# Transposing the weighted LoRA activations on VectorE and through memory instead of on TensorE, in a fused HGRN attention and LoRA-expert kernel

### What is the reference?

```python
x = x + attn(layernorm(x));  x = x + ffn(layernorm(x))

def attn(x):
    i_raw, f_raw, g = x @ Wi, x @ Wf, x @ Wg
    i = silu(i_raw) * sigmoid(-f_raw)
    a = sigmoid(f_raw)
    o = scan(o[t] = a[t] * o[t-1] + i[t])
    return (o * rsqrt(mean(o * o) + EPS) * g_norm_weight * silu(g)) @ Wo

def ffn(x):                          # E = 8 experts of rank R = 16
    out = x @ W.T
    probs = softmax(x @ gate_w.T)
    topk_w, topk_idx = top_k(probs, 2)
    wmat = (topk_w / sum(topk_w)) @ onehot(topk_idx) * 16
    h = x @ A                        # per expert and rank: 128 columns
    hw = h * wmat                    # the weighted LoRA activations
    return out + hw @ B
```

### Which lines change?

For all blocks but the last, TensorE's transposes of hw are gone. VectorE writes hw grouped by 32 ranks and transposes each 32 x 32 square in place of its own, into the tile h; ScalarE's queue stores the result to memory (`hw_rows`), and four loads, two from SyncE's queue and two from ScalarE's, bring it back as strips with the ranks on partitions, over hw. ScalarE and VectorE take the high and low parts from there, VectorE now behind its partial sums of the attention's squares. SyncE issues the loads between the store of the next block's norm statistics and their broadcast. TensorE computes the W halves of all four tiles first and then the LoRA sums tile by tile, each in two column pieces. The order of VectorE's final sums and of the next block's norm changes with it, and each tile of `attention_out` waits for the final sum of that tile's bank. In the last block, which keeps TensorE's transposes, the first W half moves ahead of the transposes of tile 2, the fourth ahead of the LoRA sums, and the last tile's LoRA sum, final sum and store go in two column pieces, in two banks.

```diff
         def bank_wo(n):
-            return tp[0] if n == NT - 1 else main[(n + 2) % 3]
+            return bank_e2(n)
+
+        def last_banks():
+            return [bank[QF], bank[QI], bank_e2(0), bank_e2(1)]
...
+        hw_flat = hw[:, :, :].rearrange("p n e -> p (n e)")
+        hw_squares = h[:, :, :].rearrange("p n e -> p (n e)")[:, 0:NT * ER]
+        def by_quad(hwT):
+            return hwT[:, :].rearrange("p (n q t) -> p q n t", q=NSQ, n=NT)
+        def hw_strip(r):
+            return hw_flat[r * SQ:(r + 1) * SQ].rearrange("p (q t) -> p q t", q=NSQ), hw_rows[:, r, :].rearrange("(q e) t -> e q t", e=SQ)
...
                 if nxt is not None:
+                    store_stats(nxt)
+                if prev is not None:
+                    hw_load(prev)           # SyncE: wait for the store, load strips 0 and 1
+                if nxt is not None:
                     broadcast_stats(nxt)
                 if prev is not None:
                     store_out(prev)
             flow(step)
-            store_out(LAST)
+            store_out(LAST, NT - 1)
+            for i, cols in enumerate((slice(0, HALF), slice(HALF, D))):
+                sp.wait_ge(s_ob, NT * NBLK + i)
+                sp.dma_start(out[LAST.par, LAST.tb * TOK + (NT - 1) * P:LAST.tb * TOK + NT * P, cols],
+                             x1[:, NT - 1, cols]).then_inc(s_out[1], 16)
...
+            def hw_store(b):                # ScalarE
+                act.wait_ge(s_hwsq, b.j + 1)
+                act.dma_start(hw_rows.rearrange("p r t -> p (r t)"), hw_squares).then_inc(s_hwrow, 16)
+            def hw_load(b):
+                act.wait_ge(s_hwrow, 16 * (b.j + 1))
+                for r in range(2, NSQ):
+                    dst, src = hw_strip(r)
+                    act.dma_start(dst, src).then_inc(s_hwraw, 16)
             def hw_hi(b):
...
+                    act.wait_ge(s_hwraw, NSQ * 16 * (b.j + 1))
+                    nc.scalar.activation(by_quad(hwT_h), hw_flat.rearrange("p (q n t) -> p q n t", q=NSQ, n=NT),
+                                         ACT.Copy).then_inc(s_hwhi, 1)
...
                     put(now, c)
+                    if c == 3:
+                        hw_store(prev)
...
                     output_gate(now, c)
                     if c == 3:
-                        hw_hi(prev)
+                        hw_load(prev)
...
+                hw_hi(prev)
                 if nxt is not None:
                     for k in range(2):
                         t1_hi(now, nxt, k)
-                act.wait_ge(s_hw, prev.j + 1)
...
+                if b is not LAST:           # VectorE, behind the product that writes hw
+                    dve.wait_ge(s_hw, b.j + 1)
+                    nc.vector.transpose(hw_squares, hw_flat).then_inc(s_hwsq, 1)
...
                     scan(now, c)
-                    if c == 3:
-                        hw_lo(prev)
...
                 squares_transposed(now)
                 partial_sums(now)
-                for n in range(NT):
-                    if nxt is not None and n % 2 == 0:
-                        norm1_centre(nxt, n // 2)
-                    final(prev, n, bank_e2(n))
-                    if nxt is not None and n % 2 == 0:
-                        norm1_apply(nxt, n // 2)
-                    if n == 2:
-                        mean_square(now)
-                        if nxt is not None:
-                            t1_lo(nxt, 0)
+                hw_lo(prev)
                 if nxt is not None:
+                    norm1_centre(nxt, 0)
+                final(prev, 0, bank_e2(0))
+                if nxt is not None:
+                    norm1_apply(nxt, 0)
+                final(prev, 1, bank_e2(1))
+                if nxt is not None:
+                    norm1_centre(nxt, 1)
+                mean_square(now)
+                final(prev, 2, bank_e2(2))
+                if nxt is not None:
+                    norm1_apply(nxt, 1)
+                final(prev, 3, bank_e2(3))
+                if nxt is not None:
+                    t1_lo(nxt, 0)
                     t1_lo(nxt, 1)
...
-            for n, src in enumerate((bank_e2(0), bank_e2(1), bank[0], bank[1])):
-                final(LAST, n, src)
+            for n in range(NT - 1):
+                final(LAST, n, last_banks()[n])
+            for i, (src, cols) in enumerate(((bank_e2(1), slice(0, HALF)), (main[0], slice(HALF, D)))):
+                dve.wait_ge(s_e2, NT * NBLK + i)
+                nc.vector.tensor_tensor(x1[:, NT - 1, cols], src[:, cols], x1[:, NT - 1, cols],
+                                        ALU.add).then_inc(s_ob, 1)
...
             def expert_second(b):
-                for n in range(2):
-                    pe.wait_ge(s_x1w, NT * b.j + n + 2)
+                for n in range(NT):
+                    pe.wait_ge(s_x1w, NT * b.j + min(n + 2, NT))
                     w_half(bank_e2(n), n, True)
                 pe.wait_ge(s_hwlo, b.j + 1)
-                for n in range(2):
+                for n in range(NT):
                     w_then_lora(bank_e2(n), n)
-                for n in range(2, NT):
-                    lora(bank_e2(n), n, slice(0, D), True, False)
-                    w_half(bank_e2(n), n, False).then_inc(s_e2, 1)
...
             def attention_out(b, n):
...
-                pe.wait_ge(s_ob, NT * (b.j - 1) + (2, 3, 3, 4)[n])
+                pe.wait_ge(s_ob, NT * (b.j - 1) + n + 1)
...
                 if prev is not None:
-                    lora_transposes(prev)
                     expert_second(prev)
...
+            dst = last_banks()
             expert_first(LAST, 0)
+            w_half(dst[0], 0, True)
             norm2_transposes(LAST, 2)
             expert_first(LAST, 1)
             norm2_transposes(LAST, 3)
             expert_first(LAST, 2)
             expert_first(LAST, 3)
-
-            dst = [bank_e2(0), bank_e2(1), bank[0], bank[1]]
+            w_half(dst[1], 1, True)
             pe.wait_ge(s_x1w, NT * LAST.j + 3)
-            w_half(dst[0], 0, True)
-            w_half(dst[1], 1, True)
+            w_half(dst[2], 2, True)
             lora_transposes(LAST)
-            w_half(dst[2], 2, True)
+            w_half(dst[3], 3, True)
             pe.wait_ge(s_hwlo, NBLK)
-            for n in range(3):
+            for n in range(NT - 1):
                 w_then_lora(dst[n], n)
-            w_half(dst[3], 3, True)
-            w_then_lora(dst[3], 3)
+            lora(dst[3], 3, slice(0, HALF), False, True).then_inc(s_e2, 1)
+            lora(main[0], 3, slice(HALF, D), True, True).then_inc(s_e2, 1)
```

More of the change, by code:

```diff
@@ L60, in hgrn_lora_moe @@
     stats_row = nc.dram_tensor("stats_row", [2 * NT, P], F32).ap()
+    hw_rows = nc.dram_tensor("hw_rows", [P, NSQ, P], F32).ap()
     ctx = ExitStack()
@@ L200, in hgrn_lora_moe @@
         s_oT, s_part = sem("osum_transposed"), sem("osq_part_ready")
+        s_hwsq, s_hwrow, s_hwraw = sem("hw_squares_transposed"), sem("hw_rows_stored"), sem("hw_transposed")
         s_t1lo, s_t2lo, s_hwlo = sem("t1_lo"), sem("t2_lo"), sem("hw_lo")
@@ L278, in load_xT, with store_stats @@
                 sp.dma_start(xT[:, :, :], xT_v[b.par, b.tb]).then_inc(s_xT, 16)
-            def broadcast_stats(b):
+            def store_stats(b):
                 sp.wait_ge(s_stT, b.j)
@@ L284, in broadcast_stats @@
                     sp.dma_start(stats_row[:, q * SQ:(q + 1) * SQ], stats1T[q * SQ:q * SQ + 2 * NT, :]).then_inc(s_row, 16)
+            def hw_load(b):
+                sp.wait_ge(s_hwrow, 16 * (b.j + 1))
+                for r in range(2):
+                    dst, src = hw_strip(r)
+                    sp.dma_start(dst, src).then_inc(s_hwraw, 16)
+            def broadcast_stats(b):
                 sp.wait_ge(s_row, NSQ * 16 * b.j)
@@ L287, in broadcast_stats, with store_out @@
                              stats_row.rearrange("c t -> (c t)").partition_broadcast(P)).then_inc(s_bc, 16)
-            def store_out(b):
-                for n in range(NT):
+            def store_out(b, tiles=NT):
+                for n in range(tiles):
                     sp.wait_ge(s_ob, NT * b.j + n + 1)
@@ L331, in _ @@
             flow(step)
-            store_out(LAST)
+            store_out(LAST, NT - 1)
[3 more added lines that the diff above has]
+                             x1[:, NT - 1, cols]).then_inc(s_out[1], 16)
             for i in range(2):
-                sp.wait_ge(s_out[i], NBLK * NT // 2 * 16)
+                sp.wait_ge(s_out[i], (NBLK * NT // 2 + i) * 16)
         @block.gpsimd
@@ L512, in routing_weights, with hw_load @@
                 nc.scalar.activation(topw[:, :, 1], gap[:, :], ACT.Sigmoid, scale=-1.0).then_inc(s_topw, 1)
-            def hw_hi(b):
-                act.wait_ge(s_hwt, b.j + 1)
-                nc.scalar.activation(hwT_h[:, :], tp[0][:, :], ACT.Copy).then_inc(s_hwhi, 1)
+            def hw_store(b):
+                act.wait_ge(s_hwsq, b.j + 1)
```

(41 more changed lines are left out.)

### What did one profiled run look like?

One profiled execution on the slowest core, in us unless ns is written; L12 is line 12 of the kernel. 1 busy time (PEld: TensorE's weight loads), 2 busy tenths in 40 slices (PEclk: granted clock), 3 DMA queues, 4 the chain that ended last, 5 costly groups with the idle time before them and its releaser, 6 DMA issues.

```text
span 520.6 us, 7251 instructions
## 1 busy us (share of the span) xinstructions
PE 514.5 (99%) x2598; PEld 440.9 (85%) x2598; DVE 416.4 (80%) x795; ACT 281.9 (54%) x620; POOL 57.4 (11%) x71
## 2 busy tenths in 40 slices
PE   8999999999999999999999999999999999999997
PEld 7888789888898888998888988889888888898887
DVE  7988898698778985899758996689966898778573
ACT  4885245514994159921798209972199613963020
POOL 3211310012000210002100030001200012000110
PEclk9999999999999999999999999999999999999999
DMA  7831040123101240011400214002130120000202
GB/s 262 290 136 42 0 162 0 42 81 119 44 1 41 82 161 1 1 63 62 161 0 2 82 41 161 1 11 93 47 137 1 41 82 0 1 1 2 81 1 81
DMA packets 15796, 34.07 MB, mean 65 GB/s; under 512 B 1680, under 2 KB 1680, under 8 KB 15632
## 3 DMA queue, kind: packets, MB, share of 16 engines
q1 hardware_dynamic: 15760, 33.61, 17.9%
HBM read 25.18 MB, written 8.42 MB: 65 GB/s over the span
## 4 chain that ended last, share of the span: by engine, by line
PE 97%; DMA 1%; DVE 1%; SPq 0%; issue 0%; DVEq 0%
PE psum_m L949 11%; PE psum_m L950 11%; PE psum_m L951 11%; PE psum_f L949 6%; PE psum_i L949 6%; PE psum_i L951 6%; PE psum_i L950 6%; PE psum_f L951 6%; PE psum_f L950 6%; PE psum_g L949 6%; PE psum_g L950 6%; PE psum_g L951 6%; PE psum_t L949 3%; PE psum_t L951 3%; PE psum_t L950 3%; DMA x_seq<-in_x 1%
## 5 line engine op out<-in xcount | busy, mean ns | idle before, releaser
L949 PE MATMUL psum_m<-wffn_h,x2T_h 128*128 128x324 f32 x188 | 59.2, 315 | 0.0
L436 ACT ACTIVATE decay<-psum_f 128x512 f32<-128x512 f32 x32 | 18.7, 583 | 73.3 <-PE psum_f L951 73.2
L950 PE MATMUL psum_m<-wffn_l,x2T_h 128*128 128x324 f32 x188 | 58.3, 310 | 0.0
L951 PE MATMUL psum_m<-wffn_h,x2T_l 128*128 128x324 f32 x188 | 58.2, 310 | 0.0
L949 PE MATMUL psum_f<-xnT_h,wproj_h 128*128 128x512 f32 (+1 forms) x132 | 51.6, 391 | 0.0
L951 PE MATMUL psum_f<-xnT_h,wproj_l 128*128 128x512 f32 (+1 forms) x132 | 51.2, 388 | 0.0
L950 PE MATMUL psum_f<-xnT_l,wproj_h 128*128 128x512 f32 (+1 forms) x132 | 51.1, 387 | 0.0
L949 PE MATMUL psum_i<-xnT_h,wproj_h 128*128 128x512 f32 x128 | 50.6, 396 | 0.0
L949 PE MATMUL psum_g<-xnT_h,wproj_h 128*128 128x512 f32 x128 | 50.6, 396 | 0.0
L950 PE MATMUL psum_i<-xnT_l,wproj_h 128*128 128x512 f32 x128 | 50.6, 395 | 0.0
L951 PE MATMUL psum_i<-xnT_h,wproj_l 128*128 128x512 f32 x128 | 50.6, 395 | 0.0
(11 more groups left out here) (181 smaller groups left out, 1236.2 us busy)
## 6 DMA issues: line engine op xcount, KB each, us to landing
x_seq<-in_x SPq DMA_DIRECT2D x7, 1024.0 KB, 5.4
xT<-in_xT SPq DMA_DIRECT2D x7, 1024.0 KB, 7.6
out<-outb SPq DMA_DIRECT2D x28, 256.0 KB, 2.0
stats_bc<-stats_row SPq DMA_DIRECT2D x7, 512.0 KB, 3.7
x_seq<-in_x SPq DMA_DIRECT2D x4, 256.0 KB, 3.8
x<-in_wo SPq DMA_DIRECT2D x1, 1024.0 KB, 5.5
out<-x SPq DMA_DIRECT2D x4, 256.0 KB, 2.0
x<-in_wproj SPq DMA_DIRECT2D x3, 256.0 KB, 5.2
```

The costliest lines, as they stand in the source:

```text
L436: nc.scalar.activation(decay[:, :], bank[QF][:, :], ACT.Sigmoid).then_inc(s_decay, 1)
L949: nc.tensor.matmul(dst, lh, rh, start=start and t == 0, stop=False)
L950: nc.tensor.matmul(dst, lh, rl, start=False, stop=False)
L951: last = nc.tensor.matmul(dst, ll, rh, start=False, stop=stop and t == len(terms) - 1)
```

### How fast was the old version?

| | |
|---|---|
| time, median of 3 runs | 522.4 us (522.33 to 522.45) |
| the profiled execution: its own time, its span | 522.44 us, 520.6 us |
| granted TensorE clock, mean | 0.999 of full speed |
| busy: TensorE matmul, VectorE, ScalarE, GpSimd | 514.5, 416.4, 281.9, 57.4 us |
| the chain that ended last, share by engine | TensorE 97%, DMA 1%, VectorE 1% |
| TensorE's transposes of hw, 32 of them | 4.8 us busy, 272 ns each |
| store of an output tile, 256 KB, issue to landing | 2.0 us, median of 28 |
| broadcast of the norm's statistics, 512 KB, issue to landing | 3.7 us, median of 7 |

### What happened to the run time?

New time over old: 0.9955, so close to no change.

The changed kernel takes 519.84 us (median of 5 runs, 519.54 to 520.07), beside 522.33 us of the kernel before (median of 5 runs, 521.74 to 522.45), run with it. The ratio is 0.9955, with a 95% interval of 0.9945 to 0.9966: 2.5 us faster, half a per cent. The profiled execution took 519.94 us, with a span of 518.1 us.

What follows compares the result with a forecast made beforehand. TensorE was taken to bound the kernel, 97% of the chain of waits being its own work. Gains of 2.0 us in seven blocks, 0.4 and 0.2 in the last sum to 2.6, giving 519.8 us, range 518.8 to 522.3.

Steps and rivals of the forecast that it cites:

- The transposes: Seven blocks that another follows: four transposes of the weighted LoRA activations leave TensorE's queue, saving 0.35 us a block.
- The LoRA sums in pieces: Same seven blocks: sums of tiles 2 and 3 in two column pieces, 0.77 us a tile against 0.74, cost 0.06 us a block.
- The net: Seven blocks: transposes saved less the cost of LoRA sums in pieces, 0.29 us a block, 2.0 us in seven.
- The W half moved into the last block's wait: Last block: the first W half fills TensorE's wait of 0.4 us for the normalized tile xn.
- The last tile in two pieces: End of the last block: adding and storing the last tile in two pieces may give 0.2 us.
- The two terms of the end: Last block: first W half filling the 0.4 us wait, and the last tile in two pieces giving perhaps 0.2 us.
- The path through memory: Seven blocks: low part ready at about 294.1 us, TensorE asks at about 294.5; stays hidden with 0.4 us left.
- The danger named in the forecast: Seven blocks: low part 1 us late, TensorE waits 0.6 us in each, time 524.0 us; slower overall had chance 0.14.

### Why was the prediction right in the sum, and where its terms were off?

The forecast was 519.8 us and a gain of 2.6 us, from four transposes fewer on TensorE in each of seven blocks and a slightly better end. Measured: 519.84 us, ratio 0.9955 (0.9945 to 0.9966). The main cause is the queue time of TensorE's transposes. TensorE was the bound (97% of the chain of waits before, 98% after), and with four transposes a block put back into its queue, everything else as changed, the seven blocks took 2.99 us longer and the whole gain was gone: 522.92 us, 1.0028 of the kernel before (1.0017 to 1.0039), and 522.50 to 523.06 us in seven of its twelve runs. So the mechanism was right. The terms were less good than the sum, and one of them had the wrong sign:

- **The transposes, said to be worth 0.35 us a block, are worth 0.43.** Put back, they lengthened each block by 0.43 us. The forecast took only the distance from their start to the next matmul's start. The matmul behind them also needed 0.23 us to the next one, where its like need 0.15, and that goes with them.
- **The LoRA sums in pieces, said to cost 0.06 us a block, cost about 0.17 together with the new order of W halves.** A sum in two column pieces took 0.78 us, four of them 3.12; the kernel before needed 2.98 for its four, 1.54 for two in pieces and 0.74 and 0.70 for two whole. The forecast counted the whole ones at 0.74, from one instance. With the transposes back in the queue, the blocks took 62.76 us beside 62.59 before, so order and pieces lose 0.17 where the transposes give 0.43. The net was 0.26 us a block and 1.85 us in seven; the forecast had 0.29 and 2.0.
- **The W half moved into the last block's wait, said to give 0.4 us, gave 0.7.** It fills a stop in which TensorE waited for a normalized tile. From the last block's sums of squares to the start of the last matmul it took 31.50 us before and 30.79 after, and 30.76 to 30.82 in three further kernels with the W half moved; none was run with it moved back alone. The wait's row counts 0.40 us from the modelled end of the matmul ahead of it. By starts, the queue stood still for 0.56 us where a matmul follows in 0.15, and the transposes behind the stop took 0.51 us to the next matmul instead of 0.35.
- **The last tile in two pieces, said to give 0.2 us, costs 0.5. This step failed.** From the start of the last matmul to the end of the span it took 3.49 us before and 3.98 after, and with only the last tile put back to one piece it took 3.49 again. The forecast looked at the shorter last addition alone. That did save 0.35 us, but the addition started 0.23 us later, as VectorE was still busy with what came before, its store went out 0.22 us later, behind the first piece's, and that store, of 94 KB, took 0.39 us longer from its issue to the end than a whole tile's of 256 KB. Why it did is not shown. The two terms of the end together give 0.21 us, not 0.6.
- **The path through memory, said to stay hidden with 0.4 us to spare, had 0.86 to 1.34 us.** VectorE was expected behind its partial sums at the old distance from TensorE. It came 0.34 us earlier: in a middle block the low part and the wait for it no longer stand ahead of the gate's product, which saved 1.05 us, and the new 0.7 us transpose put back only 0.45 of it, as VectorE had partly waited there before; TensorE's first W half itself came 0.30 us sooner behind the product that writes hw. The trip was longer than the forecast's terms: 0.7 us for the transpose, 2 for the store and 2 for the loads make 4.7, while it counted 5.4, and 5.6 us were measured from the end of hw to the start of the high part (283.80 to 289.44); each queue needs 0.8 us to issue its two loads. The Trainium skill, "DMA: Bandwidth & Descriptors", section "Anatomy of one DMA", says of transfers issued from GpSimd that a fixed cost of about 2.0 us, mostly until the write is confirmed, comes on top of the moving of the data. The trace, with transfers issued from SyncE and ScalarE, lies near that fixed cost with the moving included: medians of 2.1 us for the 256 KB store and of 2.0 and 2.2 us for the 64 KB loads, and 1.9 to 4.1 us over all of them.
- **The danger named in the forecast is real, but was met once in 21 blocks.** It was that the trip might come 1 us late in every block. In no block of the changed kernel's trace did TensorE wait for it. In the kernel with the last tile whole, one store's loads went out 4.3 us behind it instead of 2.1, and TensorE waited 0.41 us in that block; two other blocks had only 0.45 and 0.24 us to spare. In the kernel with the transposes put back TensorE did not wait for it either.
- **The new order of W halves pays for itself only as a cover.** With the trip kept and two W halves ahead of the first LoRA sum, as before, TensorE waited seven times, 15.2 us in all, and the kernel took 538.54 us in its one run.

The blocks and the end explain 2.06 us by the two traces. Of the profiled pair's 2.5 us, 0.44 us more arose ahead of the first block's sums of squares, where the changed kernel's third tile of x came sooner; three further kernels with the same start of the program reached that point at 53.41 to 53.62 us, the changed kernel at 53.53 and the kernel before at 53.97. The later, larger set of runs of the kernel before had a median of 522.06 us, which leaves 2.2 us of gain and fits the 2.06 better. Whether the 0.44 us is chance stays open, as there is one trace of the kernel before. So part of the closeness of 519.84 to the forecast is luck: the terms add up to about half a microsecond less than was forecast. In the blocks, 0.08 us more from the transposes and 0.11 us more lost nearly cancel, and the 0.44 us of the start stands in for the 0.4 us that the end fell short of.

### What carries over to other kernels?

Where one engine's queue is the whole time, moving a small job off it saves the job's own distance between starts and also the slower start of what follows it, even if the new way round is longer (here 8.3 us from the activations to their low part, 4.3 before); what has to be found is enough independent work on the bound engine to cover the new way. Read the reserve from the trace, from the end of the last producer to the weight load that needs it, in every block, and compare it with the spread of a DMA's landing, not with its median. And splitting the last store pays only if the addition and the queue ahead of it are free by then and the smaller store lands no later than the whole one; here neither held.

### What did the runs show of the hardware that was not expected?

- A TensorE stop can cost more than its row says: a matmul row's wait of 0.40 us left the queue 0.72 us longer by starts (0.56 standing still, 0.16 in slower transposes behind it). Where the row was that of a weight load, 0.41 us in the kernel with the last tile whole, the block grew by 0.40 us.
- Of seven stops of 2.0 to 2.4 us, two were followed by a lower granted clock, 0.66 of full speed on average over one stretch of 5 us and 0.84 and 0.87 over two of 6 us (of the two levels, 1.2 and 2.4 GHz, full speed is the upper); the other five left it at 1.0. What sets the two apart stays open.
- The product that writes hw regrouped by 32 ranks takes 0.69 us, as the plain one did. VectorE's transpose makes only 32 x 32 squares, which is why this path needs the trip through memory. The Trainium skill, "VectorE: DVE Perf Modes", in its section on the three transpose paths, says of VectorE's transpose that it makes blocks of 32 x 32 only, and that TensorE's path does the full 128 x 128.
- ScalarE stands still while it waits to issue loads: ahead of the loads behind the one late store it was idle for 2.66 us, and that, not the data alone, made the low part late.
- A smaller store can land later than a larger one: the last tile's column pieces of 162 and 94 KB took 2.3 and 2.4 us from issue to landing, whole tiles of 256 KB 2.0.
